# Expert weights split in place in a ring of three, with the small expert tiles spread among the big ones

## The chip, the cores and the metric

The kernel runs on one core of a Trainium2 chip. The metric is device time in microseconds (us): the median over runs of the whole kernel, lower is better.

## What is computed

One decoder layer on x of 16 sequences by 256 tokens by 256 channels, float32:

```python
x = x + window_attention(layernorm(x))           # windows of 8 tokens, 16 heads
x = x + cross_attention(layernorm(x), ctx_768)   # 77 context rows, 16 heads of 64
n = layernorm(x)                                 # mixture of 8 experts, one per token
top1 = argmax(softmax(n @ router_w + router_b))
for i in range(8):
    a, g = split(n @ w1[i] + b1[i])              # w1[i]: 256 x 2048
    y = (a * sigmoid(g)) @ w2[i] + b2[i]         # w2[i]: 1024 x 256
    out += where(top1 == i, y, 0)
x = x + out
```

The change lies in the last line's mixture of experts.

## The kernel before

**Two stages.** `trunk` (lines 143 to 1489) computes both attentions and the router, stores the tokens to HBM and scatters their numbers into one region per expert. `experts` (from line 1492) then walks over expert tiles. A tile is up to 256 rows (here called B, big) or up to 128 rows (S, small) that all go to one expert. There are always 23 tiles, 16 B and 7 S; which expert a tile belongs to is found on the chip (`locate`, line 1721), so that every tile loads its own weights by a register. `IS_BIG` (line 43) says which tile number is of which size: before, tiles 0 to 15 are B and 16 to 22 are S. Slots in the tables of experts and rows are kept apart for the two sizes (`SLOT_OF`, line 45), so the order of the tile numbers is free.

**Weights.** A tile needs three pieces of 1 MB: two halves of w1 (pieces 0 and 1) and w2 (piece 2). A product in float32 is made of three passes in a reduced format: high times high, high times low, low times high. So each piece is split. SyncE (SP) loads it into `staged` (one buffer for each piece, line 123, shared with the attention's `qkv` tile), ScalarE (ACT) rounds it into `whigh` (`high_part`, line 1884), VectorE (DVE) subtracts into `wlow` (`low_part`, line 1787). `whigh` and `wlow` have two buffers each. SP may load piece i of tile t when `w_split[i]` says that piece i of tile t-1 is split (line 1598).

**One tile on each engine.** The hidden layer of a tile is cut into four items, q = 0 to 3. On TensorE (PE), tile t of the loop (line 2036) issues: hidden item 2, down 0, hidden 3, down 1, the transposes of tile t+2's tokens, hidden items 0 and 1 of tile t+1 with down 2 and down 3 of tile t between them. For a B, an item is 24 matmuls of 256 columns (line 1997) and its down part 12 (line 2030). For an S, an item is a bias matmul and 6 matmuls of 512 columns (line 2007), and its down part is 6 matmuls; before that its gated values are transposed on PE (`turn_gated`, line 2010) into the same PSUM bank, rounded by ACT (line 1913) and subtracted by DVE (`gate_low`, line 1818, tile `glow`). Because of that bank, a hidden item whose second predecessor belongs to an S waits for that predecessor's `glow`:

```python
if item >= 2 and not IS_BIG[(item - 2) // PAIRS_HID]:   # lines 1988, 1989
    pe.wait_ge(g_split, item - 1)
```

All engines work strictly in the order of their own list. DVE's list for tile t (line 1841): the gates (lines 1804, 1808) of items 2 and 3, each followed by the late `glow` of an S or the early one of a B and by one `low_part` of tile t+1; the gates of items 0 and 1 of tile t+1; then `finish` (line 1839: adds the residual, writes `ys`); then `low_part` of piece 0 of tile t+2. `finish` waits for the last down matmul and for `x2_biased`.

**Rows in and out.** GpSimd (POOL), tile t (line 1708): add b2 to the residual rows (`bias_x2`, line 1684, signals `x2_biased`), scatter the tile's `ys` with one indirect DMA for each 128 rows (line 1692) after a tiny instruction that carries the wait (line 1666), gather the rows of tile t+4 (line 1674). The gather needs the row numbers `ids_now`, which SP loads (line 1622) once the scatter of tile t has landed (`y_stored`, line 1620). POOL stands still at the gather until they are there, and `bias_x2` of tile t+1 comes behind it.

**SP's list**, tile t (line 1641): pieces 1 and 2 of tile t+2, wait for `finish` of t, biases of t+2, piece 0 of t+3, wait for `y_stored`, row numbers of t+4. At the start (lines 1625 to 1639): the three pieces of tile 0, row numbers of tiles 0 to 3, biases of tiles 0 and 1, the three pieces of tile 1, piece 0 of tile 2.

Of the kernel before, what the change touches and what calls it, by code (L numbers as in the profile page):

```python
# [25 lines left out]
P = 128  # L26
# [16 lines left out]
IS_BIG = [True] * BIG + [False] * SMALL  # L43
# [59 lines left out]
def decoder_layer(nc, x, ctx_768, w_qkv, b_qkv, w_proj, b_proj, bias_table, Wq, Wk, Wv, Wo, bo,  # L103
                  router_w, router_b, w1, b1, w2, b2, out):
    tokens = nc.dram_tensor("tokens", (B * N, 2 * C), F32, kind="Internal").ap()
    ids = nc.dram_tensor("ids", (E * REGION, 1), I32, kind="Internal").ap()
    k_cols = nc.dram_tensor("k_cols", (B, P, CH * CTX), F32, kind="Internal").ap()
    v_rows = nc.dram_tensor("v_rows", (B, CTX, INNER), F32, kind="Internal").ap()
    b1_cols = nc.dram_tensor("b1_cols", (E, P, 2 * HC), F32, kind="Internal").ap()
    b1_rows = nc.dram_tensor("b1_rows", (B1_PIECES, E * 2 * HC, P), BF16, kind="Internal").ap()  # L110

    def half_of(ap, j, half):

        rows = ap[bass.ds(j, 1)].rearrange("a (k r) c -> r (a k) c", r=WS)
        return rows[SHIFT:WS] if half == 0 else rows[0:SHIFT]

    with ExitStack() as whole:
        def keep(name, shape, dt=F32):
            return whole.enter_context(nc.sbuf_tensor(name, shape, dt))

        ident = keep("ident", [P, P])
        identb = keep("identb", [P, P], BF16)
        staged = keep("staged", [P, 3, HC * C])
        counts = keep("counts", [P, E])
        e_less_8 = keep("e_less_8", [P, E])
        xs = keep("xs", [P, 4, 2, 2 * C])
# [8 lines left out]
        w_in = [whole.enter_context(nc.semaphore(f"w_in{i}")) for i in range(3)]  # L135
        tables = unit_rows, slot_no, slot_row, region_row
        trunk(nc, x, ctx_768, w_qkv, b_qkv, w_proj, b_proj, bias_table, Wq, Wk, Wv, Wo, bo, router_w, router_b, b1,
              w1, w2, half_of, tokens, tokens_stored, ids, scattered, ident, identb, staged, w_in, counts, e_less_8, tables, xs,
              b1_cols, b1_rows, b1_stored, k_cols, v_rows, ones)
        experts(nc, w1, w2, b2, out, tokens, tokens_stored, ids, scattered, ident, staged, w_in, counts, e_less_8, tables, xs,  # L140
                b1_cols, b1_rows, b1_stored, ones)


def trunk(nc, x, ctx_768, w_qkv, b_qkv, w_proj, b_proj, bias_table, Wq, Wk, Wv, Wo, bo, router_w, router_b, b1,
          w1, w2, half_of, tokens, tokens_stored, ids, scattered, ident, identb, staged, w_in, counts, e_less_8, tables, xs,
# [5 lines left out]
    with ExitStack() as st:  # L151
# [38 lines left out]
        qkv = staged.rearrange("p i n -> p (i n)").rearrange("p (i n) -> p i n", i=WS)  # L190
# [1301 lines left out]
def experts(nc, w1, w2, b2, out, tokens, tokens_stored, ids, scattered, ident, staged, w_in, counts, e_less_8, tables, xs,  # L1492
# [5 lines left out]
    PIECES = 3  # L1498
    unit_rows, slot_no, slot_row, region_row = tables
    with ExitStack() as st:  # L1500
        def sb(name, shape, dt=F32):
            return st.enter_context(nc.sbuf_tensor(name, shape, dt))
# [24 lines left out]
        wlow = [sb(f"wlow{i}", [P, PIECES, HC * C], F32R) for i in range(2)]  # L1527
# [14 lines left out]
        located = sem("located")  # L1542
        w_high = [sem(f"w_high{i}") for i in range(PIECES)]
# [46 lines left out]
        def _(sp):  # L1590
# [4 lines left out]
            def load_piece(t, e, i, wait=True):  # L1595
                if wait:

                    sp.wait_ge(w_split[i], t)
                if i < KC:
                    src = w1[bass.ds(e, 1), i * P:(i + 1) * P, :].rearrange("a p n -> p (a n)")  # L1600
                    sp.dma_start(staged[:, i, :], src).then_inc(w_in[i], 16)  # L1601
                else:
                    src = w2[bass.ds(e, 1)].rearrange("a (k p) n -> p (a k) n", p=P)
                    sp.dma_start(staged[:, i, :].rearrange("p (k n) -> p k n", k=HC), src).then_inc(w_in[i], 16)  # L1604
# [23 lines left out]
            for i in range(PIECES):  # L1628
                load_piece(0, first, i, wait=False)
# [87 lines left out]
        def _(dve):  # L1717
# [246 lines left out]
        def _(pe):  # L1964
# [13 lines left out]
            def hidden(t, q):  # L1978

                par, item = t % 2, t * PAIRS_HID + q  # L1980
                if q == 0:
# [8 lines left out]
                if IS_BIG[t]:  # L1990
                    for c in range(PAIR):
                        for part in range(2):
                            w = part * HID + (q * PAIR + c) * P
                            passes = [(lhs[par][:, k, w:w + P], rhs[:, par, k, :]) for k in range(KC)
                                      for lhs, rhs in ((whigh, xhigh), (whigh, xlow), (wlow, xhigh))]
                            for i, (lhs, rhs) in enumerate(passes):
                                ins = mm(psH[:, q % 2 * PAIR + c, part, :], lhs, rhs, start=i == 0, stop=i == len(passes) - 1)  # L1997
                else:
                    def both(rows):
# [4 lines left out]
                    passes += [(lhs[:, par, k, 0:P], both(rhs[par][:, k, :])) for k in range(KC)  # L2004
                               for lhs, rhs in ((xhigh, whigh), (xhigh, wlow), (xlow, whigh))]
# [14 lines left out]
            def down(t, q):  # L2020
                par = t % 2
# [4 lines left out]
                for c in range(PAIR):  # L2026
                    k = q * PAIR + c
                    for half in range(halves(t)):
                        for i, (lhs, rhs) in enumerate(((ghigh, whigh), (ghigh, wlow), (glow, whigh))):
                            ins = mm(psY[:, half, 0:C], lhs[:, q, c, half * P:(half + 1) * P],  # L2030
                                     rhs[par][:, KC, k * C:(k + 1) * C],
# [45 lines left out]
```

## Time and profile before

| | us |
|---|---|
| median of 3 runs | 1222.53 (1222.27 to 1223.45) |
| span of the profiled execution, first to last instruction | 1220.4 |
| its time against the median: the span lies below it by | 2.1 |
| PE busy with matmuls, share of the span | 1090.2, 89% |
| DVE, ACT, POOL busy | 834.4, 586.6, 630.0 |
| bytes moved | 134.09 MB, 110 GB/s on average |

The times of the profile count from the first instruction. The trunk ends near 805 us; the experts' first matmul is at 836 us, tiles 0 to 15 end near 1123 us, and the S tiles fill the rest. An engine's idle time is listed with its releaser, the instruction that ended it.

### The profile page before, as it was taken

What the parts mean: (1) busy time and instruction counts of PE and PEld (TensorE: products, weight loads), DVE (VectorE), ACT (ScalarE), POOL (GpSimd) and SP (SyncE); (2) the same over time, 40 slices, a digit from 0 to 9 for tenths busy, and PEclk for the clock granted to TensorE, in tenths of its full rate; (3) what the DMA queues carried; (4) which work ended last, traced back from release to release, by engine and by line L of the source; (5) the groups of instructions that cost most, each with busy time, mean ns of one, the idle gap of its engine ahead of it and who ended that gap; (6) DMA issues with size and microseconds to landing.
All of it is one profiled execution on the core that took longest, in us unless ns stands there. A gap on an engine that the chain in (4) does not pass through costs nothing. (4 is left out here: it accounts for less than half of the span.)

```text
span 1220.4 us, 21281 instructions
## 1 busy us (share of the span) xinstructions
PE 1090.2 (89%) x7718; PEld 907.9 (74%) x7718; DVE 834.4 (68%) x1517; ACT 586.6 (48%) x1000; POOL 630.0 (52%) x526
## 2 busy tenths in 40 slices
PE   4999689999999989998999999915999999999887
PEld 2655457777777778686778888705999999998665
DVE  4699346878648877568785444444887888888674
ACT  1254433445515445423555454314766766676553
POOL 6349207667537684567584233223356655665342
PEclk9999799999999999999999999956999999999999
DMA  8533301111120101201111111036657766776771
GB/s 190 149 123 122 102 21 45 47 31 39 35 67 18 44 25 47 55 11 31 39 36 40 46 48 39 19 105 194 221 192 261 244 225 213 247 247 216 255 246 61
DMA packets 94020, 134.09 MB, mean 110 GB/s; under 512 B 40929, under 2 KB 75444, under 8 KB 88029
## 3 DMA queue, kind: packets, MB, share of 16 engines
q1 hardware_dynamic: 78813, 111.68, 29.4%
q0 software_dynamic: 15104, 21.06, 6.2%
q8 instruction: 62, 1.02, 0.4%
q14 instruction: 41, 0.34, 0.1%
HBM read 111.50 MB, written 23.91 MB: 111 GB/s over the span
## 5 line engine op out<-in xcount | busy, mean ns | idle before, releaser
L1884 ACT ACTIVATE whigh<-staged 128x2048 fp32r<-128x2048 f32 x69 | 132.5, 1920 | 66.6 <-DMA staged<-in_L_ffn_w 66.4
L1787 DVE TENSOR_TENSOR wlow<-staged,whigh 128x2048 fp32r<-128x2048 f32 x69 | 157.8, 2286 | 7.3 <-ACT whigh L1884 7.3
L1997 PE MATMUL psH<-xhigh,whigh 128*128 128x256 f32 x512 | 145.5, 284 | 3.0 <-DVE wlow L1787 1.5
L1997 PE MATMUL psH<-xlow,whigh 128*128 128x256 f32 x512 | 143.8, 281 | 0.0
L1997 PE MATMUL psH<-xhigh,wlow 128*128 128x256 f32 x512 | 143.7, 281 | 0.0
L1394 PEld LDWEIGHTS psD<-vo,pT 128*128 128x128 f32 x1024 | 123.9, 192 | 24.2 <-issue 20.5
L1394 PE MATMUL psD<-vo,pT 128*128 128x128 f32 x1024 | 134.1, 278 | 6.9 <-issue 5.2
L1666 POOL TENSOR_TENSOR idle<-e_less 128x1 f32<-128x1 f32 x42 | 50.5, 1202 | 172.5 <-DMA ids_now<-ids 101.0
L748 ACT ACTIVATE pT<-psA 77x512 f32<-77x512 f32 x128 | 75.9, 593 | 70.4 <-PE psA L1376 67.9
L704 ACT ACTIVATE o2T<-psA 128x512 f32<-128x512 f32 x64 | 38.2, 597 | 141.8 <-PE psA L1404 141.2
L476 POOL TENSOR_TENSOR ve<-mv,eps 128x2 f32<-128x2 f32 x32 | 6.2, 193 | 190.5 <-DVE mv L988 120.3
L1997 PEld LDWEIGHTS psH<-xhigh,whigh 128*128 128x128 f32 x512 | 97.8, 191 | 3.8 <-DVE xlow L1793 1.8
L1997 PEld LDWEIGHTS psH<-xlow,whigh 128*128 128x128 f32 x512 | 97.2, 190 | 0.0
L1997 PEld LDWEIGHTS psH<-xhigh,wlow 128*128 128x128 f32 x512 | 97.1, 190 | 0.0
L2030 PE MATMUL psY<-whigh,ghigh 128*128 128x256 f32 x312 | 90.0, 289 | 1.3 <-DVE ys L1839 1.2
L1158 PE MATMUL psW<-wqkv,xnT 128*128 128x512 f32 (+1 forms) x256 | 89.4, 493 | 1.6 <-ACT xnT L611 1.6
L2030 PE MATMUL psY<-wlow,ghigh 128*128 128x256 f32 x312 | 87.0, 279 | 0.0
L2030 PE MATMUL psY<-whigh,glow 128*128 128x256 f32 x312 | 87.0, 279 | 0.0
L902 DVE TENSOR_REDUCE nm<-psD 128x4 bf16<-128x308 f32 x128 | 61.2, 478 | 33.4 <-PE psD L1264 29.4
L1368 PE MATMUL psA<-qT,kT 64*77 64x256 f32 x512 | 75.0, 388 | 0.0
L1692 POOL DMA_INDIRECT out<-ys,ids_now x39 | 69.5, 1782 | 9.2 <-issue 9.0
L1900 ACT ACTIVATE sig<-psH,b1s 128x256 f32<-128x256 f32 x128 | 53.4, 468 | 40.1 <-PE psH L1997 39.9
(268 smaller groups left out, 2858.2 us busy)
## 6 DMA issues: line engine op xcount, KB each, us to landing
staged<-in_L_ffn_w SPq DMA_DIRECT2D x69, 1024.0 KB, 5.4
tokens<-out_rows POOLq DMA_DIRECT2D x32, 256.0 KB, 6.4
kT<-k_cols SPq DMA_DIRECT2D x16, 308.0 KB, 2.9
vo<-v_rows SPq DMA_DIRECT2D x16, 308.0 KB
xb<-in_x SPq DMA_DIRECT2D x32, 128.0 KB
b2s<-in_L_ffn_b SPq DMA_DIRECT2D x23, 128.0 KB
k_cols<-qT SPq DMA_DIRECT2D x4, 616.0 KB
v_rows<-pT SPq DMA_DIRECT2D x4, 616.0 KB
```

The source lines that it names most:

```text
L748: then(act, nc.scalar.activation(pT[0:CTX, u % 4, :], ps[0:CTX, :], ACT.Exp, scale=D2 ** -0.5), a_done, value)
L902: then(dve, nc.vector.tensor_reduce(nm[:, t, 4 * m:4 * m + 4], ps[:, 0:4 * CTX].rearrange("p (h k) -> p h k", h=4), axis=X, op=ALU.max, ne ...
L1158: ins = mm(dst, xnT[:, c, i, :], wqkv[:, c, cols], start=c == 0, stop=c == KC - 1)
L1368: mm(ps[0:CTX, i * N:(i + 1) * N], kT[rows, 2 * w + i, :], qT[rows, 2 * w + i, :], start=True, stop=False)
L1394: ins = mm(ps[:, m * P:(m + 1) * P], pT[:, (2 * w + m % 2) % 4, (m // 2) * N + t * P:(m // 2) * N + (t + 1) * P], vo[:, 4 * w + m, :], sta ...
L1666: nc.gpsimd.tensor_tensor(idle[:, i:i + 1], e_less_8[:, 0:1], e_less_8[:, 0:1], ALU.add)
L1692: nc.gpsimd.indirect_dma_start(out=out.rearrange("b n c -> (b n) c"), out_offset=bass.IndirectOffsetOnAxis(ap=ids_now[:, slot, half:half + ...
L1787: tt(wlow[par][:, i, :], staged[:, i, :], whigh[par][:, i, :].bitcast(F32), ALU.subtract)\
L1884: nc.scalar.activation(whigh[par][:, i, :], staged[:, i, :], ACT.Copy).then_inc(w_high[i], 1)
L1900: ins = nc.scalar.activation(sig[:, q % 2, c, :], psH[:, q % 2 * PAIR + c, 1, :], ACT.Sigmoid, bias=b1s[:, t % 2, k:k + 1])
L1997: ins = mm(psH[:, q % 2 * PAIR + c, part, :], lhs, rhs, start=i == 0, stop=i == len(passes) - 1)
L2030: ins = mm(psY[:, half, 0:C], lhs[:, q, c, half * P:(half + 1) * P], rhs[par][:, KC, k * C:(k + 1) * C], start=k == 0 and i == 0, stop=k = ...
```

## The change

`IS_BIG` becomes B B and then seven times B B S, so the S tiles are numbers 4, 7, 10, 13, 16, 19 and 22. `staged` goes; `qkv` gets a buffer of its own in the trunk. A ring of three buffers `wraw` takes the loads, each with its own semaphore, and `wlow` lies at the same addresses: DVE writes the low part over the raw weights. `whigh` stays at two. A load may now start when PE has done with the tile three before: for w1, all its hidden items (`h_full`), for w2, its last down matmul (`y_full`). SP's order changes: at the start, the weights of tile 1 wait until the token rows of tile 0 have landed, and both w1 pieces of tile 2 follow; in tile t, w2 of t+2 and both w1 pieces of t+3 come first, and no weights are loaded between the biases and the row numbers.

```diff
-IS_BIG = [True] * BIG + [False] * SMALL
+IS_BIG = [True, True] + [True, True, False] * SMALL
...
-        staged = keep("staged", [P, 3, HC * C])
...
-        qkv = staged.rearrange("p i n -> p (i n)").rearrange("p (i n) -> p i n", i=WS)
+        qkv = sb("qkv", [P, WS, 3 * C])
...
-        wlow = [sb(f"wlow{i}", [P, PIECES, HC * C], F32R) for i in range(2)]
+        with ExitStack() as same:
+            wraw = [same.enter_context(nc.sbuf_tensor(f"wraw{i}", [P, PIECES, HC * C], F32)) for i in range(WDEPTH)]
+        wlow = [sb(f"wlow{i}", [P, PIECES, HC * C], F32R) for i in range(WDEPTH)]
...
-            def load_piece(t, e, i, wait=True):
-                if wait:
-
-                    sp.wait_ge(w_split[i], t)
+            def load_piece(t, e, i):
+
+                k = t % WDEPTH
+                if t >= WDEPTH and i < KC:
+                    sp.wait_ge(h_full, (t - WDEPTH) * PAIRS_HID + PAIRS_HID)
+                elif t >= WDEPTH:
+                    sp.wait_ge(y_full, t - WDEPTH + 1)
...
             load_bias(0, first)
             load_bias(1, second)
+            sp.wait_ge(xs_in[0], gathered(0))
             for i in range(PIECES):
                 load_piece(1, second, i)
-            load_piece(2, expert(2), 0)
+            third = expert(2)
+            for i in range(KC):
+                load_piece(2, third, i)
 
             def tile(t, slot, par):
                 if exists(t + 2):
                     e = expert(t + 2)
-                    load_piece(t + 2, e, 1)
                     load_piece(t + 2, e, KC)
+                if exists(t + 3):
+                    later = expert(t + 3)
+                    for i in range(KC):
+                        load_piece(t + 3, later, i)
                 sp.wait_ge(y_done, t + 2)
                 if exists(t + 2):
                     load_bias(t + 2, e)
-                if exists(t + 3):
-                    load_piece(t + 3, expert(t + 3), 0)
...
-                tt(wlow[par][:, i, :], staged[:, i, :], whigh[par][:, i, :].bitcast(F32), ALU.subtract)\
+                k = t % WDEPTH
+                tt(wlow[k][:, i, :], wraw[k][:, i, :], whigh[par][:, i, :].bitcast(F32), ALU.subtract)\
...
-                act.wait_ge(w_in[i], 16 * (t + 1))
-                nc.scalar.activation(whigh[par][:, i, :], staged[:, i, :], ACT.Copy).then_inc(w_high[i], 1)
+                k = t % WDEPTH
+                act.wait_ge(w_in[i][k], 16 * (t // WDEPTH + 1))
+                nc.scalar.activation(whigh[par][:, i, :], wraw[k][:, i, :], ACT.Copy).then_inc(w_high[i], 1)
```

The matmuls take `wlow[t % 3]` in place of `wlow[t % 2]`; nothing else of them changes.

## Rows read from the trace of the kernel before

**Rows 1.** The page's busy tenths of PE in 40 equal slices.

```profile
PE   4999689999999989998999999915999999999887
```

**Rows 2.** Windows, S stage: PE, PEld, DVE, ACT, POOL busy (count), clock, DMA, GB/s.

```profile
1180.00:1200.00 20.00, 17.11 (x91) 12.74 (x90) 16.47 (x20) 12.92 (x18) 11.19 (x7) 1.00 0.75 254
```

**Rows 3.** Waits, 830 to 1221 us: total us, times, longest us.

```profile
ACT whigh L1884 <- DMA staged<-in_L_ffn_w: 44.0, 31, 2.7
...
PE psH L2007 <- DVE glow L1818: 13.7, 24, 1.9
...
PE psY L2030 <- DVE ys L1839: 1.2, 2, 0.6
```

**Rows 4.** Timeline of PE, last down matmul of tiles 11, 14, 15: start, us.

```profile
1056.00 0.28 PE L2030 MATMUL psY<-whigh,glow 128*128 128x256 f32 x1
...
1107.28 0.28 PE L2030 MATMUL psY<-whigh,glow 128*128 128x256 f32 x1
...
1122.59 0.28 PE L2030 MATMUL psY<-whigh,glow 128*128 128x256 f32 x1
```

**Rows 5.** Timeline of PE: first matmuls (L2007) of three S items, one transpose; brackets: idle.

```profile
1126.80 0.37 PE L2007 MATMUL psH<-b1r,ones 3*128 3x512 bf16 x1 [1.10 <-DVE glow L1818]
...
1141.59 0.37 PE L2007 MATMUL psH<-b1r,ones 3*128 3x512 bf16 x1 [1.95 <-DVE glow L1818]
...
1154.62 0.38 PE L2016 MATMUL psH<-ident,gated 128*128 128x128 f32 x2
...
1156.13 0.37 PE L2007 MATMUL psH<-b1r,ones 3*128 3x512 bf16 x1 [0.43 <-DVE glow L1818]
```

**Rows 6.** Windows (columns as in rows 2): clock below full, and at full.

```profile
1142.00:1147.00 5.00, 5.00 (x19) 3.87 (x20) 4.06 (x4) 2.63 (x3) 0.00 (x0) 0.66 0.50 193
157.00:159.00 2.00, 0.32 (x3) 0.13 (x2) 0.65 (x2) 0.34 (x1) 1.25 (x1) 1.00 0.28 84
```

**Rows 7.** Timeline of POOL and PE at the experts' start.

```profile
828.76 1.02 POOL L1674 DMA_INDIRECT xs<-tokens,ids_now  x1 [0.31 <-issue]
...
835.99 1.12 PE L1974 MATMUL psT<-ident,xs 128*128 128x128 f32 x4 [33.27 <-DMA xs<-tokens,ids_now]
```

**Rows 8.** Line 1674, issue to landing of one gather: issued 831.40, then 834.79.

```profile
DMA to landing us min/median/max: 5.9/5.9/5.9
...
DMA to landing us min/median/max: 3.5/3.5/3.5
```

**Rows 9.** Timeline of DVE: finish of tile 11; finish of tile 15 and after it.

```profile
1056.68 0.69 DVE L1839 TENSOR_TENSOR ys<-psY,xs 128x512 f32<-128x512 f32 x1
...
1122.90 0.69 DVE L1839 TENSOR_TENSOR ys<-psY,xs 128x512 f32<-128x512 f32 x1 [0.41 <-PE psY L2030]
1123.51 2.28 DVE L1787 TENSOR_TENSOR wlow<-staged,whigh 128x2048 fp32r<-128x2048 f32 x1
...
1126.24 0.41 DVE L1818 TENSOR_TENSOR glow<-psH,ghigh 128x256 fp32r<-128x256 f32 x1
```

**Rows 10.** Timeline of PE, ACT, DVE: end of a B item, sigmoids, gates, next work.

```profile
1114.32 0.28 PE L2030 MATMUL psY<-whigh,ghigh 128*128 128x256 f32 x1
...
1114.52 0.84 ACT L1900 ACTIVATE sig<-psH,b1s 128x256 f32<-128x256 f32 x2 [0.30 <-PE psH L1997]
...
1115.39 0.88 DVE L1804 SCALAR_TENSOR_TENSOR gated<-psH,b1s,sig 128x256 f32<-128x256 f32 x2
1116.19 2.28 DVE L1787 TENSOR_TENSOR wlow<-staged,whigh 128x2048 fp32r<-128x2048 f32 x1
```

**Rows 11.** Timeline of POOL, from finish to the next bias: slowest and fastest of 12.

```profile
901.99 2.17 POOL L1666 TENSOR_TENSOR idle<-e_less 128x1 f32<-128x1 f32 x1 [0.86 <-DVE ys L1839]
...
918.48 1.29 POOL L1684 TENSOR_TENSOR xs<-xs,b2s 128x512 f32<-128x512 f32 x1
...
953.82 2.17 POOL L1666 TENSOR_TENSOR idle<-e_less 128x1 f32<-128x1 f32 x1 [0.86 <-DVE ys L1839]
...
967.58 1.30 POOL L1684 TENSOR_TENSOR xs<-xs,b2s 128x512 f32<-128x512 f32 x1
```

More of the change, by code:

```diff
@@ L134, in decoder_layer @@
         scattered = [whole.enter_context(nc.semaphore(f"scattered{i}")) for i in range(2)]
-        w_in = [whole.enter_context(nc.semaphore(f"w_in{i}")) for i in range(3)]
         tables = unit_rows, slot_no, slot_row, region_row
         trunk(nc, x, ctx_768, w_qkv, b_qkv, w_proj, b_proj, bias_table, Wq, Wk, Wv, Wo, bo, router_w, router_b, b1,
-              w1, w2, half_of, tokens, tokens_stored, ids, scattered, ident, identb, staged, w_in, counts, e_less_8, tables, xs,
+              w1, w2, half_of, tokens, tokens_stored, ids, scattered, ident, identb, counts, e_less_8, tables, xs,
               b1_cols, b1_rows, b1_stored, k_cols, v_rows, ones)
-        experts(nc, w1, w2, b2, out, tokens, tokens_stored, ids, scattered, ident, staged, w_in, counts, e_less_8, tables, xs,
+        experts(nc, w1, w2, b2, out, tokens, tokens_stored, ids, scattered, ident, counts, e_less_8, tables, xs,
                 b1_cols, b1_rows, b1_stored, ones)
 def trunk(nc, x, ctx_768, w_qkv, b_qkv, w_proj, b_proj, bias_table, Wq, Wk, Wv, Wo, bo, router_w, router_b, b1,
-          w1, w2, half_of, tokens, tokens_stored, ids, scattered, ident, identb, staged, w_in, counts, e_less_8, tables, xs,
+          w1, w2, half_of, tokens, tokens_stored, ids, scattered, ident, identb, counts, e_less_8, tables, xs,
           b1_cols, b1_rows, b1_stored, k_cols, v_rows, ones):
@@ L1489, in _, with experts @@
             turn(NG - 1, False)
-def experts(nc, w1, w2, b2, out, tokens, tokens_stored, ids, scattered, ident, staged, w_in, counts, e_less_8, tables, xs,
+def experts(nc, w1, w2, b2, out, tokens, tokens_stored, ids, scattered, ident, counts, e_less_8, tables, xs,
             b1_cols, b1_rows, b1_stored, ones):
@@ L1498, in experts @@
     PIECES = 3
+    WDEPTH = 3
     unit_rows, slot_no, slot_row, region_row = tables
@@ L1542, in experts @@
         located = sem("located")
+        w_in = [[sem(f"w_in{i}_{k}") for k in range(WDEPTH)] for i in range(PIECES)]
         w_high = [sem(f"w_high{i}") for i in range(PIECES)]
@@ L1593, in expert @@
                 return sp.value_load(tile_ei[0:1, slot:slot + 1], min_val=0, max_val=E - 1)
-            def load_piece(t, e, i, wait=True):
-                if wait:
-                    sp.wait_ge(w_split[i], t)
+            def load_piece(t, e, i):
[4 more added lines that the diff above has]
+                    sp.wait_ge(y_full, t - WDEPTH + 1)
                 if i < KC:
                     src = w1[bass.ds(e, 1), i * P:(i + 1) * P, :].rearrange("a p n -> p (a n)")
-                    sp.dma_start(staged[:, i, :], src).then_inc(w_in[i], 16)
+                    sp.dma_start(wraw[k][:, i, :], src).then_inc(w_in[i][k], 16)
                 else:
                     src = w2[bass.ds(e, 1)].rearrange("a (k p) n -> p (a k) n", p=P)
-                    sp.dma_start(staged[:, i, :].rearrange("p (k n) -> p k n", k=HC), src).then_inc(w_in[i], 16)
+                    sp.dma_start(wraw[k][:, i, :].rearrange("p (k n) -> p k n", k=HC), src).then_inc(w_in[i][k], 16)
             def load_bias(t, e):
@@ L1628, in _ @@
             for i in range(PIECES):
-                load_piece(0, first, i, wait=False)
+                load_piece(0, first, i)
             sp.wait_ge(located, 2)
@@ L1980, in hidden @@
                 par, item = t % 2, t * PAIRS_HID + q
+                high, low = whigh[par], wlow[t % WDEPTH]
                 if q == 0:
@@ L1993, in hidden @@
                             w = part * HID + (q * PAIR + c) * P
-                            passes = [(lhs[par][:, k, w:w + P], rhs[:, par, k, :]) for k in range(KC)
-                                      for lhs, rhs in ((whigh, xhigh), (whigh, xlow), (wlow, xhigh))]
+                            passes = [(lhs[:, k, w:w + P], rhs[:, par, k, :]) for k in range(KC)
+                                      for lhs, rhs in ((high, xhigh), (high, xlow), (low, xhigh))]
                             for i, (lhs, rhs) in enumerate(passes):
@@ L2003, in hidden @@
                     passes = [(ones[0:B1_PIECES, :], both(b1r[0:B1_PIECES, par, :]))]
-                    passes += [(lhs[:, par, k, 0:P], both(rhs[par][:, k, :])) for k in range(KC)
-                               for lhs, rhs in ((xhigh, whigh), (xhigh, wlow), (xlow, whigh))]
+                    passes += [(lhs[:, par, k, 0:P], both(rhs[:, k, :])) for k in range(KC)
+                               for lhs, rhs in ((xhigh, high), (xhigh, low), (xlow, high))]
                     for i, (lhs, rhs) in enumerate(passes):
@@ L2020, in down @@
             def down(t, q):
-                par = t % 2
+                high, low = whigh[t % 2], wlow[t % WDEPTH]
                 pe.wait_ge(g_split, t * PAIRS_HID + q + 1)
@@ L2028, in down @@
                     for half in range(halves(t)):
-                        for i, (lhs, rhs) in enumerate(((ghigh, whigh), (ghigh, wlow), (glow, whigh))):
+                        for i, (lhs, rhs) in enumerate(((ghigh, high), (ghigh, low), (glow, high))):
                             ins = mm(psY[:, half, 0:C], lhs[:, q, c, half * P:(half + 1) * P],
-                                     rhs[par][:, KC, k * C:(k + 1) * C],
+                                     rhs[:, KC, k * C:(k + 1) * C],
                                      start=k == 0 and i == 0, stop=k == HC - 1 and i == 2)
```

## The prediction

> **What bounds the kernel now.** I read the page's slices first, because a stage's limit shows there. PE is at nine tenths or more through the B tiles and falls to eight in the last slices, the S tiles [rows 1]. A window inside the S stage says who is short: PE is busy 17.11 of 20 us, DVE 16.47, ACT 12.92, and the DMA engines 0.75 of the time; nobody is full [rows 2]. So a chain bounds that stage, and the list of waits names it: PE idles 13.7 us in 24 places for `glow`, while ACT's 44.0 us of waiting for weights hardly reaches PE; in the B tiles PE loses 1.2 us in two places, where `finish` came late [rows 3].
>
> Next I read PE's clock of work. From the last down matmul of tile 11 to that of tile 14, three B tiles, 51.28 us pass, 17.1 a tile [rows 4]. Tile 15 takes 15.31, since PE works on two short items of an S in it. Within the S stage each item's first matmul stands behind the `glow` of the item before the last, 0.43 us as a rule [rows 5]. Two costs stand out there. The last item of the first S after a B waited 1.10. And one item waited 1.95, behind a late load; right after it the clock was on average 0.66 over 5 us, that is, partly at the lower of its two levels, which cost 0.34 times 5, 1.7 us [rows 6]. A stretch of two us with 1.68 idle elsewhere left it at 1.00.
>
> At the start, PE's first transposes wait for the gathered rows of tile 0 until 835.99 [rows 7]. The second half of that gather was issued at 828.76, when SP's list had already put two pieces of tile 1's weights, 2 MB, into its queue.
>
> **The change, part by part.**
>
> *Start.* SP's new wait keeps tile 1's weights back until those rows have landed. A gather issued into that traffic took 5.9 us, one issued after it 3.5 [rows 8]. 828.76 plus 3.5 is 832.3, against 835.99: 3.6 us gained. The bounds are 0 (something else is late) and 3.7; the nearest rows are the gathers themselves, so I take 3.6. Behind SP's wait stand five loads of weights, and nothing else. ACT asks for the first of them only after tile 0's first item, its sigmoids and its gates, so PE's work on that item covers the delay. If that cover were gone, tile 1 would wait for the 3.6 us by which these loads start later, and the gain would be used up.
>
> The Trainium skill (DMA: Bandwidth & Descriptors, § Queues, rings and completion order) says that every DMA engine takes turns between queues, packet by packet. Its fit in § Anatomy of one DMA — SWDGE (gpsimd) path, 2 us plus bytes over 436 GB/s, makes 1.2 us of the 0.5 MB, so sharing would cost only about that, and the gain would be an estimated 1.2 and the sum 2.4 higher. The gather's rows [rows 7, 8] show more than that and decide.
>
> *Loads.* The ring lets every load start when PE has left the buffer, a tile or more before ACT needs it. ACT's waits for weights should go. In the B tiles that buys nothing, PE has no hole there. In the S stage it removes what exceeds 0.43 in a few of the 24 waits; these are in the 13.7. Splitting itself is as before, three pieces a tile on ACT and DVE; writing in place reads and writes as many bytes, so I cost it at nothing, on DVE's own durations. SP's waits for `h_full` and `y_full` come after its wait for the scatter of the tile before, later than what they ask for. The three loads now go out together, after the row numbers; the biases of the tile after next queue behind what is left of them, with half a tile to spare.
>
> *The order.* PE's work is the same 23 tiles; only its holes change. I follow one B, B, S, B.
>
> Behind the second B comes `finish`, then a `low_part`, then the gate and the `glow` of the S's item 1, for which its item 3 waits. At tile 15 this ran 1122.90, 1123.51, 1126.24, and PE went on at 1126.80 [rows 9], the 1.10 us above. It now happens at each S. Last time no `low_part` follows (no tile 23), so I count six times 1.10 and once 0.43: 7.0.
>
> From S to B a new hole arises, that no row shows: item 1 of the B waits for `glow` of the S's item 3, which stands on DVE behind the gates of the B's item 0. After a B item ends on PE, the sigmoids start 0.20 later (1114.32 to 1114.52), the gates at 1115.39, DVE's next work at 1116.19, 1.87 in all [rows 10]. A small `glow` started there lets PE go 0.56 later (1126.24 to 1126.80): 2.43. PE meanwhile has a transpose and a small down part, 1156.13 less 0.43 less 1154.62, 1.08. The hole is 1.35, six times: 8.1. Bounds: 0.43, as between two S, and 2.0, if ACT is busy when the sigmoids are due.
>
> Then POOL. From the start of its wait instruction after a `finish` to the end of the next `bias_x2`, with two scatters and two gathers, it takes 15.1 at the fastest (953.82 to 968.88) and 17.8 at the slowest (901.99 to 919.77) of twelve [rows 11]. Between two B this hides under 17.1. But the second B of each triple takes PE only 15.31, and POOL then gathers a B for four tiles on. `finish` of the first B, with a B behind it, starts 0.68 after its last down matmul (1056.00 to 1056.68), lasts 0.69 and hands over to POOL; so `finish` of the second can start at 0.68 + 0.69 + 15.1, 16.5, where PE would allow 15.31 + 0.31 (1122.59 to 1122.90), 15.6 [rows 4, 9, 11]. It is 0.9 late at the fastest loop, 3.6 at the slowest, 0 if the scatter returns sooner than in any row. I take 1.2, near the fastest, as no load is queued any more between the biases and the row numbers. This lateness goes through the same chain into the S's item 3: six times, 7.2. (In the last triple there is nothing to gather.)
>
> The hole before item 3 is then 2.3 us, longer than the 1.95 after which the clock fell, at 1.7 us a time [rows 6]. I count two of six: 3.4; bounds 0 and 10.2.
>
> *Sum.* New holes: 7.0 + 8.1 + 7.2 + 3.4 = 25.7. They replace 13.7 and 1.7 of clock, 15.4. With the start, -3.6, and the two late finishes, -1.2, the change is +25.7 - 15.4 - 4.8 = +5.5. The profiled span, 1220.4, lies 2.1 under the median; that part stays, so 1222.5 + 5.5 = **1228.0**.
>
> **Rivals.** *POOL is in time* (the side of faster): the scatter's landing and the row numbers come quicker without a load in their way, `finish` is never late, the holes stay at 1.1 and the clock at full. 7.0 + 8.1 - 15.4 - 4.8 = -5.1: 1217.4. For it: in twelve rows the loop varies by 2.7, so traffic matters. Against: even the fastest is 0.9 too long. It decides at a loop of 14.2 us.
>
> *Late, but the clock holds*: 5.5 - 3.4 = +2.1: 1224.6, within a measurement of no change. For it: only one such hole in the S stage lowered the clock, and the new ones have a full B before and behind.
>
> *The S tiles run at PE's pace*: with the loads early, and a B on each side, ACT and DVE find time and no hole is left: -15.4 - 4.8 = -20.2, 1202.3. For it: DVE has spare time over a triple. Against: the 0.43 recurs where no load was late, so the chain and not the load makes it, and DVE's order is unchanged.
>
> *The ring does not overlap as written* (the two allocations fall apart): no time changes by that, so it is no case of its own.
>
> **How the numbers follow.** Chances: forecast 0.43, POOL in time 0.26, late with a full clock 0.22, PE's pace 0.09. The forecast's own range goes from 1225 to 1238 (all six clock drops, and POOL later than 1.2). The range for eight in ten leaves out PE's pace and the top: 1214 to 1236. 0.2%, 2.4 us, is about what a measurement can tell from no change. Faster by more: 0.35; within: 0.22; slower: 0.43.
>
> **What would show it.** Right: first transposes near 832.3; ACT's wait for weights near zero; before an S's item 3 an idle of about 2.3 us and before item 1 of the B behind an S about 1.35, both released by `glow`; `finish` of the second B standing about a us after its last matmul, released by POOL; the clock lower after some of these. Wrong: if these holes are absent or 0.43, or if POOL's loop falls under 14.2 us, the kernel is faster; if the holes are there and the clock stays full everywhere, it is the third case. If the start does not move, the gather was held by something other than the weights.

## The result, and the profile after

The kernel after took 1229.36 us (median of 4 runs, 1228.03 to 1229.99); the kernel before took 1222.99 beside it. The ratio is 1.0054, 95% interval 1.0037 to 1.0072: slower by half a per cent. The profiled execution has a span of 1227.9 us with a mean granted clock of 0.970, against 1220.4 and 0.975 before; the spans differ by 7.5.

The page's slices of PE first, to set beside [rows 1]:

```profile
PE   4999689999999999998999999808999898999998
```

The row of eights at the end has turned into nines, with single eights inside the stage of the experts, around the second and third S tile. (The 0 lies in PE's wait before that stage.)

Then the waits, as for [rows 3]. The kernel after, waits from 830 to 1228 us (who waits, for whom: total us, times, longest):

```profile
PE psH L2019 <- DVE glow L1828: 10.7, 7, 1.9
...
PE psH L2009 <- DVE glow L1828: 8.0, 6, 1.3
PE psH L2009 <- DVE wlow L1797: 1.9, 2, 1.6
...
PE psY L2042 <- DVE ys L1849: 1.2, 2, 1.0
```

The first line (L2019 is the S's hidden item) stood at 13.7 us in 24 places before and is now 10.7 in 7: fewer holes, each longer. The second (L2009, a B's item) is new: six holes behind the six S that have a B after them. Of the wait for `wlow`, 1.6 belongs to the start and 0.3 is new. No line of ACT waiting for weights is left, where [rows 3] had 44.0 us.

The timeline of PE shows the places (start, length; in brackets the idle time before and its releaser). First the transposes of tile 0, then three S items with a B item behind each of the first two (the line of 966.53 is the S's first down part, which waits for `finish` of the B before it):

```profile
831.73 1.11 PE L1985 MATMUL psT<-ident,xs 128*128 128x128 f32 x4 [28.72 <-DMA xs<-tokens,ids_now]
...
915.87 0.58 PE L2019 MATMUL psH<-b1r,ones 3*128 3x512 bf16 x1 [1.92 <-DVE glow L1828]
927.24 0.35 PE L2009 MATMUL psH<-xhigh,whigh 128*128 128x256 f32 x1 [1.33 <-DVE glow L1828]
...
966.53 0.35 PE L2042 MATMUL psY<-whigh,ghigh 128*128 128x256 f32 x1 [0.98 <-DVE ys L1849]
969.39 0.37 PE L2019 MATMUL psH<-b1r,ones 3*128 3x512 bf16 x1 [1.92 <-DVE glow L1828]
979.29 0.36 PE L2009 MATMUL psH<-xhigh,whigh 128*128 128x256 f32 x1 [1.33 <-DVE glow L1828]
...
1121.53 0.37 PE L2019 MATMUL psH<-b1r,ones 3*128 3x512 bf16 x1 [1.54 <-DVE glow L1828]
```

The pattern comes six times. The hole before the S's item 3 is 1.92, 1.92, 1.92, 1.49, 1.54 and 1.42, and 0.43 at the last S, which no B follows. The hole before item 1 of the B is 1.33 each time. The transposes at the start come at 831.73; [rows 7] had 835.99.

The hole of 1.33 from ACT's and DVE's side, timeline of the kernel after from 924.8 us on:

```profile
924.82 0.38 PE L2028 MATMUL psH<-ident,gated 128*128 128x128 f32 x2
...
925.01 0.84 ACT L1911 ACTIVATE sig<-psH,b1s 128x256 f32<-128x256 f32 x2 [4.86 <-PE psH L2009]
...
925.74 0.38 ACT L1924 ACTIVATE ghigh<-psH 128x256 fp32r<-128x256 f32 x1
925.88 0.88 DVE L1814 SCALAR_TENSOR_TENSOR gated<-psH,b1s,sig 128x256 f32<-128x256 f32 x2 [3.08 <-ACT sig L1911]
...
926.68 0.41 DVE L1828 TENSOR_TENSOR glow<-psH,ghigh 128x256 fp32r<-128x256 f32 x1
```

The S's last gated values are turned by PE at 924.82, but their rounding on ACT stands behind the B's sigmoids, and their subtraction on DVE behind the B's gates. PE goes on 0.56 after the start of `glow`, at 927.24, as the prediction had read from [rows 9].

POOL's timeline, from the wait after the first B's `finish` to the bias of the second, and the next wait:

```profile
896.98 2.17 POOL L1675 TENSOR_TENSOR idle<-e_less 128x1 f32<-128x1 f32 x1 [0.86 <-DVE ys L1849]
...
907.66 0.19 POOL L1675 TENSOR_TENSOR idle<-e_less 128x1 f32<-128x1 f32 x1 [4.11 <-DMA ids_now<-ids]
...
910.78 1.29 POOL L1693 TENSOR_TENSOR xs<-xs,b2s 128x512 f32<-128x512 f32 x1
912.94 2.17 POOL L1675 TENSOR_TENSOR idle<-e_less 128x1 f32<-128x1 f32 x1 [0.86 <-DVE ys L1849]
```

This loop takes 15.1 us (896.98 to 912.07), and `finish` follows it at once, so that POOL idles only 0.86 between the bias and its next work: `finish` had waited for POOL. Over the six triples the loop is 15.1, 16.7, 15.9, 15.1, 15.1 and 15.1; the fastest of [rows 11] was 15.1 as well.

Last the windows behind the first, second, fifth and sixth of these S holes (columns as in [rows 2]; the clock is the last but two):

```profile
916.00:922.00 6.00, 6.00 (x21) 4.94 (x21) 4.16 (x4) 0.77 (x2) 2.48 (x2) 0.50 0.53 200
...
970.00:973.00 3.00, 3.00 (x12) 2.43 (x11) 1.86 (x2) 0.77 (x2) 2.19 (x1) 0.55 0.61 229
1122.00:1125.00 3.00, 3.00 (x19) 2.49 (x20) 2.64 (x4) 0.66 (x2) 2.19 (x1) 1.00 0.85 320
1171.00:1174.00 3.00, 3.00 (x20) 2.50 (x19) 2.64 (x4) 0.66 (x2) 2.25 (x2) 1.00 0.94 363
```

A clock of 0.50 is the lower level, 1.2 GHz. It fell within two us of the end of the first four holes (1023 to 1028 us has 0.81, 1074 to 1080 has 0.82) and stayed at 2.4 GHz behind the last two, of 1.54 and 1.42. What that costs I take from the distance between one S's item 3 and the next. It is 53.52, 51.16, 50.50, 50.48 and 49.10 us; less the idle time inside, 49.29, 47.74, 47.68, 47.61, and 46.35 for the one without a drop. So the four drops cost 2.9, 1.4, 1.3 and 1.3: 6.9 us.

The balance: 10.7 + 8.0 + 1.2 + 0.3 + 6.9 = 27.1 new, 13.7 + 1.7 + 1.2 = 16.6 gone, and 4.3 gained at the start: +6.2 of the 7.5 by which the spans differ. The 1.3 left over I can't assign to a row.

### The profile page after: what moved, and what is told of

Read it like the earlier page. It is cut to its first block and busy times, and to the rows that moved or that the text cites. A ratio compares the mean times of both kernels' runs of the same rounds, so it can differ in the third digit from the quotient of the medians.

```text
span 1227.9 us, 21275 instructions
## 1 busy us (share of the span) xinstructions
PE 1096.8 (89%) x7718; PEld 913.3 (74%) x7718; DVE 829.2 (68%) x1517; ACT 585.7 (48%) x1000; POOL 630.2 (51%) x526
## 5 line engine op out<-in xcount | busy, mean ns | idle before, releaser
L1797 DVE TENSOR_TENSOR wlow<-wraw,whigh 128x2048 fp32r<-128x2048 f32 x69 | 159.0, 2304 | 6.2 <-ACT whigh L1895 6.2
L2009 PE MATMUL psH<-xhigh,whigh 128*128 128x256 f32 x512 | 145.9, 285 | 11.4 <-DVE glow L1828 8.0
L1675 POOL TENSOR_TENSOR idle<-e_less 128x1 f32<-128x1 f32 x42 | 58.6, 1394 | 181.5 <-DVE ys L1849 98.1
L2009 PE MATMUL psH<-xlow,whigh 128*128 128x256 f32 x512 | 143.5, 280 | 0.0
L2009 PE MATMUL psH<-xhigh,wlow 128*128 128x256 f32 x512 | 143.4, 280 | 0.0
L1895 ACT ACTIVATE whigh<-wraw 128x2048 fp32r<-128x2048 f32 x69 | 132.4, 1919 | 21.5 <-DMA wraw<-in_L_ffn_w 21.4
L2009 PEld LDWEIGHTS psH<-xhigh,whigh 128*128 128x128 f32 x512 | 98.0, 191 | 13.9 <-DVE gated L1814 9.3
L2009 PEld LDWEIGHTS psH<-xlow,whigh 128*128 128x128 f32 x512 | 97.3, 190 | 0.0
L2009 PEld LDWEIGHTS psH<-xhigh,wlow 128*128 128x128 f32 x512 | 97.0, 189 | 0.0
L1156 PE MATMUL psW<-wqkv,xnT 128*128 128x512 f32 (+1 forms) x256 | 88.6, 489 | 1.6 <-ACT xnT L609 1.6
L1814 DVE SCALAR_TENSOR_TENSOR gated<-psH,b1s,sig 128x256 f32<-128x256 f32 x128 | 55.9, 478 | 46.5 <-ACT sig L1911 46.1
```

Source lines behind the costliest of these rows:

```text
L1156: ins = mm(dst, xnT[:, c, i, :], wqkv[:, c, cols], start=c == 0, stop=c == KC - 1)
L1675: nc.gpsimd.tensor_tensor(idle[:, i:i + 1], e_less_8[:, 0:1], e_less_8[:, 0:1], ALU.add)
L1797: tt(wlow[k][:, i, :], wraw[k][:, i, :], whigh[par][:, i, :].bitcast(F32), ALU.subtract)\
L1814: ins = nc.vector.scalar_tensor_tensor(gated[:, q % 2, c, :], psH[:, q % 2 * PAIR + c, 0, :], b1s[:, par, q * PAIR + c:q * PAIR + c + 1], ...
L1895: nc.scalar.activation(whigh[par][:, i, :], wraw[k][:, i, :], ACT.Copy).then_inc(w_high[i], 1)
```

## The experiments

All ratios are to the kernel before on the same chip; the kernel after stands at 1.0054.

### Which part does what

**no_start_wait** takes SP's wait for the first gathered rows out of the kernel after.

```diff
-            sp.wait_ge(xs_in[0], gathered(0))
```

> The changed kernel without SP's wait for tile 0's rows at the start. Theory that the first gather stood behind tile 1's weights: PE's first transposes 3.7 us later, 1233. Theory that the gather was held by something else: the start as in the changed kernel, 1229.

1233.21 us, ratio 1.0092 (1.0070 to 1.0114). The timeline of PE in this kernel:

```profile
837.47 1.12 PE L1984 MATMUL psT<-ident,xs 128*128 128x128 f32 x4 [32.77 <-DMA xs<-tokens,ids_now]
```

From the issue of tile 0's second gather (829.87) to the transposes it is 7.60 us here; with the wait, 3.57 in the kernel after (828.16 to 831.73) and 3.67 in ring_alone; 7.23 in the kernel before. The wait is worth some 4 us, and it is the weights sent out ahead of the gather that hold it.

**ring_alone** is the kernel after in the old order, **order_alone** the kernel before in the new one.

```diff
# ring_alone, against the kernel after
-IS_BIG = [True, True] + [True, True, False] * SMALL
+IS_BIG = [True] * BIG + [False] * SMALL
# order_alone, against the kernel before
-IS_BIG = [True] * BIG + [False] * SMALL
+IS_BIG = [True, True] + [True, True, False] * SMALL
```

> The ring and the new order of SP's list, but the tiles in the old order (16 B, then 7 S). Holes theory (the cost comes from the B and S boundaries, the gain from the start): PE's first transposes about 3.7 us earlier, in the S stage 24 waits of 0.43 and one of 1.10, 11 us in place of 13.7, no clock drop (1.7), no late finish among the B tiles (1.2): 1213, between 1211 and 1217. Ring theory (three loads sent out together slow POOL's loop and the row numbers, so the ring itself costs): 1223 or more, with finish late among the B tiles.

> The kernel before with only the tile order changed. Holes theory: the holes of the changed kernel (10.7 us before an S's item 3, 8.0 before item 1 of the B behind it, about four drops of the clock) without its gain at the start: 1233, between 1230 and 1238. Ring theory: the order costs nothing by itself, 1223 or less.

ring_alone: 1218.09 us, ratio 0.9957 (0.9939 to 0.9974). order_alone: 1241.51 us, ratio 1.0154 (1.0128 to 1.0180). Waits of ring_alone, and one of its S items in PE's timeline:

```profile
PE psH L2019 <- DVE glow L1828: 9.7, 21, 1.5
PE psH L2019 <- DMA b1r<-b_rows: 5.0, 3, 2.2
...
1184.05 0.37 PE L2019 MATMUL psH<-b1r,ones 3*128 3x512 bf16 x1 [2.24 <-DMA b1r<-b_rows]
```

Waits of order_alone:

```profile
PE psH L2007 <- DVE glow L1818: 11.2, 7, 1.9
...
PE psH L1997 <- DVE glow L1818: 8.4, 7, 1.4
...
PE psY L2030 <- DVE ys L1839: 2.5, 3, 1.0
```

So the two halves of the change pull apart: the ring gains 0.4%, 3.6 of its 5 us at the start (3.67 in place of 7.23), and the order loses 1.5%. The holes belong to the order, with the ring or without. Both figures are off from what was expected, though. The ring gave less because a wait came up that the S stage of the kernel before does not have: `b1r`, the biases, which are sent out behind 3 MB of weights. The order alone lost more, and its mean clock was 0.963, where the kernel after has 0.970. The sum of the two, +1.1%, is more than the +0.5% of both together. Of the 12.8 us between the spans of order_alone (1240.7) and the kernel after, 6.1 are the start (837.79 against 831.73) and 2.2 these waits. The rest I put down to the lower clock: five drops behind its S tiles, two of them double, where the kernel after has four, one of them double, and a longer stretch at the lower level at its start.

### The four terms behind the new order

**early_bias** lets POOL add b2 for the next tile ahead of its gather, so that `finish` need not wait for the row numbers. Its tiny wait instructions write to a column each, which makes the `idle` tile larger.

```diff
-        idle = sb("idle3", [P, 2])
+        idle = sb("idle3", [P, 2 * NT + DEPTH])
...
-                    carry_waits(0)
+                    carry_waits(t)
...
-                carry_waits(1)
+                carry_waits(NT + t)
...
-                bias_x2(t, slot)
                 scatter(t, slot)
+                if exists(t + 1):
+                    bias_x2(t + 1, (t + 1) % DEPTH)
                 if exists(t + 4):
                     gather(t + 4, slot)
...
+            bias_x2(0, 0)
             tiles(tile)
```

> The changed kernel, with POOL adding b2 for tile t+1 before it waits for the row numbers of tile t+4. Holes theory: finish of the second B is never late, the hole before an S's item 3 shrinks to about 1.1 us, PE no longer waits for finish; 11.9 us of holes become 7, and if the clock no longer drops after holes of 1.1, another 8.5 go: 1216, or 1224 if the clock drops all the same. If POOL's loop is not the cause of the long holes: 1229 as now.

1226.16 us, ratio 1.0028 (1.0013 to 1.0044). The trace shows what was expected: holes before item 3 of 0.92, no wait for `ys`, no drop of the clock behind the S tiles. The time does not: some 10 us of the expected gain are missing. The B tiles are slower. From one item's first matmul to that of the down part behind it, every B item takes 2.84 us or more; in the kernels before and after, in ring_alone and in order_alone it is a repeating mix of 2.73 and 2.83. Nothing in the edit touches PE, except that the larger idle tile moves the tiles allocated behind it.

**pad_only** is the kernel after with the larger idle tile and nothing else; **early_bias2** is early_bias with that tile at the end of SBUF, so that no other one moves.

```diff
# pad_only, against the kernel after
-        idle = sb("idle3", [P, 2])
+        idle = sb("idle3", [P, 2 * NT + DEPTH])
# early_bias2, against early_bias
-        idle = sb("idle3", [P, 2 * NT + DEPTH])
+        idle_old = sb("idle3", [P, 2])
...
         ys = sb("ys", [P, 2, 2, C])
+        idle = sb("idle_wide", [P, 2 * NT + DEPTH])
```

> The kernel after, with only POOL's idle tile made as large as in early_bias (50 columns instead of 2), so that every tile behind it in SBUF (ids_now, xhigh, xlow, sig, gated, ghigh, glow, ys) lies 192 bytes further. In early_bias every B item took PE 2.84 us or more, where all the other kernels show a repeating mix of 2.73 and 2.83. Theory that the shifted addresses cost this: the same 2.84 everywhere and transposes of 0.45 instead of 0.14, some 0.16 us an item over 64 items: about 1239 against 1229 for the kernel after. Rival, that the pace came from POOL's new order or from something else in that run: 1229, and the mix of 2.73 and 2.83 as before.

> early_bias again (POOL adds b2 for the next tile ahead of its gather), with the wide idle tile at the end of SBUF, so that no other address differs from the kernel after. Theory (the lateness of POOL and the clock drops that follow it cost what the trace of after shows, and early_bias lost it again through its addresses): holes before an S's item 3 of 0.92, no wait for ys, no drop of the clock: 4.8 + 1.2 + 8.5 less than 1229.4, about 1215. Rival, that POOL's new order itself slows PE: 1226, as early_bias, with B items of 2.84 or more.

pad_only: 1231.28 us, ratio 1.0075 (1.0051 to 1.0098). early_bias2: 1221.71 us, ratio 1.0005 (0.9992 to 1.0017). Two B tiles between S tiles, groups of PE by line (count, busy us, mean ns of one). The kernel after, 1130.5 to 1170:

```profile
L2009 PE MATMUL psH<-xlow,whigh 128*128 128x256 f32 x56 | 15.6, 279 | 0.0
```

pad_only, 1134 to 1174:

```profile
L2009 PE MATMUL psH<-xlow,whigh 128*128 128x256 f32 x56 | 15.8, 282 | 0.0
```

early_bias has 281 in such a stretch, early_bias2 has 279. The same matmul takes longer when the tiles lie 192 bytes further, and in pad_only all the 54 B items that their down part follows directly take 2.84 to 2.93, where in early_bias2 there is the mix again. So the address theory holds for the pace. For the time it was too large: pad_only should have lost 10 us to the kernel after and lost 2.6, which the two intervals can't tell from nothing. Slower B tiles leave POOL more time, and with that it fits that the holes before item 3 fell to 1.24 and 1.25 in the last three triples and the wait for `ys` to 0.2. And early_bias2 did not come to 1215: its waits show where the next one stood.

```profile
PE psT L1989 <- DMA xs<-tokens,ids_now: 31.7, 5, 29.4
...
PE psH L2013 <- DVE glow L1832: 8.0, 6, 1.3
...
PE psH L2023 <- DVE glow L1832: 5.9, 7, 0.9
PE psH L2013 <- DVE wlow L1801: 3.3, 7, 1.5
```

2.3 us of new waits for gathered rows (31.7 less the start) and 1.8 for `wlow` (3.3 less the start), of which the kernel after has 0.3 as well. A B's rows, gathered under the three loads, take 7.9 us from issue to landing in the median over this kernel's loop, at most 9.6; the kernel after has 7.5 and 9.2, the kernel before 6.7 and 7.8. Against the kernel after, early_bias2 gains 0.5%, 6 us. POOL's lateness (10.7 less 5.9, and 1.2 of waits for `ys`) and the 6.9 of clock behind it make 12.9; less 3.8 for what was late next, 9.1 should have come. The 3 between I can't assign.

**filled_holes** puts 20 matmuls that nobody reads ahead of the S's item 3.

```diff
+        psZ = st.enter_context(nc.psum_tensor("psZ", [P, 512], F32))
...
+                if not IS_BIG[t] and exists(t + 1):
+                    for _ in range(20):
+                        mm(psZ[:, 0:P], ones[:], ones[:], start=True, stop=True)
```

> The kernel after, with 20 extra bf16 matmuls of 128 columns that nobody reads (into a spare PSUM bank) ahead of the S's item 3, where PE waits 1.4 to 1.9 us; the output does not change. They fill the hole and cost nothing as long as they are shorter than it. Theory (the clock falls because PE stands idle there): no half-level stretches behind the S tiles, 8.5 us of clock back: about 1221. Rival (the clock falls for another reason, the two holes together or the mix of matmuls): the drops stay, 1229 or a little more.

1220.76 us, ratio 0.9993 (0.9978 to 1.0008). Windows of this kernel right behind its first two S holes:

```profile
915.00:921.00 6.00, 5.85 (x41) 5.13 (x42) 5.15 (x4) 0.86 (x3) 2.76 (x2) 1.00 0.55 206
...
964.50:967.50 3.00, 3.00 (x20) 2.49 (x19) 2.63 (x4) 0.66 (x2) 2.28 (x2) 1.00 0.66 253
```

The clock stays at 2.4 GHz behind every S tile that a B follows, and the kernel is 0.6% faster than the one after, 7.5 us, with no useful work moved. So the clock falls because PE stands idle before item 3. What the drops cost can't be read off this run alone: without them POOL's loop takes 15.1 in all six triples, and the 1.2 us of waits for `ys` are gone too. From tile 0's transposes to the last matmul the two profiles differ by 9.8 us; the 6.9 that the distances between the S tiles gave has room in that, but is not all of it.

**glow_first** lets ACT round and DVE subtract the S's last values ahead of the B's sigmoids and gates.

```diff
-                    gate(t + 1, 0)
                     late_low(t + 1, 0)
+                    gate(t + 1, 0)
...
-                    sigmoids(t + 1, 0)
                     late_high(t + 1, 0)
+                    sigmoids(t + 1, 0)
```

> The kernel after, with one change at the border from an S to a B: ACT rounds and DVE subtracts the S's last gated values before, not behind, the sigmoids and gates of the B's item 0. Theory (this hole is DVE's and ACT's order and nothing else): the six holes of 1.33 before item 1 of the B fall to about 0.1, the holes before the S's item 3 stay as they are (1.4 to 1.9), and 7 to 8 us are gained: 1221.5. If the shorter idle in all also spares the drops of the clock, up to 8.5 more: 1213. Rival (the gates of the B's item 0 come later and take its place, as item 2 needs them): the hole moves to item 2, 1229.

1220.51 us, ratio 0.9992 (0.9978 to 1.0006). Waits of this kernel:

```profile
PE psH L2019 <- DVE glow L1828: 10.4, 7, 1.9
...
PE psH L2009 <- DVE glow L1828: 1.9, 6, 0.3
```

The holes before item 1 fall from 8.0 to 1.9 us and the ones before item 3 stay: the order on two engines made them. Three drops of the clock are left behind the S tiles in place of four, none of them double, so the gain of 7.6 us (0.62%) holds a share of clock as well.

### Can one have both?

**ring_bias** is ring_alone with one of the three loads behind the biases.

```diff
                     later = expert(t + 3)
-                    for i in range(KC):
-                        load_piece(t + 3, later, i)
+                    load_piece(t + 3, later, 0)
                 sp.wait_ge(y_done, t + 2)
                 if exists(t + 2):
                     load_bias(t + 2, e)
+                if exists(t + 3):
+                    load_piece(t + 3, later, 1)
```

> ring_alone (the ring of three with the S tiles at the end) with one load moved: of the three loads that SP sends together in tile t, the second half of w1 for tile t+3 goes out behind the biases of tile t+2 and not ahead of them. Theory (in ring_alone the S items wait up to 2.2 us for b1r because 3 MB of weights are queued ahead of the biases): the waits of 5.0 us for b1r go, and so does the one drop of the clock behind them; 5 to 6 us less than ring_alone: ratio about 0.991 to before, 1212. Rival (the biases are late because SP itself comes late, held by the scatter of the tile before): the waits for b1r stay, ratio 0.996, 1218.

1224.04 us, ratio 0.9997 (0.9985 to 1.0009): 0.4% slower than ring_alone. Its waits:

```profile
POOL idle L1676 <- DMA ids_now<-ids: 102.9, 19, 9.8
...
PE psH L2020 <- DVE glow L1829: 13.7, 22, 1.9
...
PE psY L2043 <- DVE ys L1850: 1.1, 1, 1.1
```

The waits for `b1r` are gone, as the theory had it. But the load now lies in front of the row numbers: POOL's wait for them grows from 88.6 us in ring_alone to 102.9, `finish` comes late, and the wait for `glow` is back at the 13.7 us of [rows 3], with three drops of the clock in the S stage where ring_alone had one. Neither theory had this outcome.

**ring_glow** is ring_bias with the late values first everywhere, as in glow_first but at all four items; **ring_late** is the same on ring_alone.

> ring_bias, and every late rounding and subtraction of an S item's gated values goes ahead of the sigmoids and gates that it stood behind, on ACT and on DVE, everywhere. Theory (the 0.43 us that PE waits at nearly each S item are ACT's and DVE's order): they fall to about 0.1, 20 times, 6 to 7 us less than ring_bias: 1206. Rival (the chain through the transpose is what takes the time, or the gates that now come later hold PE in its place): no change, 1212.

> ring_alone (old order, ring of three, all three loads ahead of the biases), with the late values of the S items ahead of the sigmoids and gates everywhere, as in ring_glow. Theory (in ring_bias the moved load came to lie in front of the row numbers, which made finish late and gave back what the biases had cost; ring_alone's order is the better one, and the late values are worth 2 us wherever they are): the waits for b1r of 5 us or a little more stay, the holes of 0.43 are 0.32, ratio to before about 0.994, 1216. Rival (the S stage then runs into the biases, which land at a time set by the loads): the 2 us turn into longer waits for b1r, ratio 0.996, 1218.

ring_glow: 1222.12 us, ratio 0.9977 (0.9965 to 0.9989). ring_late: 1217.81 us, ratio 0.9963 (0.9949 to 0.9977). The holes of 0.43 become 0.32, not 0.1: ACT's and DVE's order is the small part of them, the rest is the chain itself. On ring_bias that brings 0.2%, with intervals that just overlap; on ring_alone it brings nothing that shows, since the waits for `b1r` grow from 5.0 to 6.5 us and the clock falls twice where it fell once: the rival.

**mix_all** joins, in the new order, early_bias2, the late values first everywhere, and in front of an S the `low_part` of piece 0 ahead of `finish`.

```diff
                         low_tokens(t + 2, par)
+                        if not IS_BIG[t + 1]:
+                            low_part(t + 2, par, 0)
...
                 finish(t, slot)
-                if exists(t + 2):
+                if exists(t + 2) and IS_BIG[t + 1]:
                     low_part(t + 2, par, 0)
```

> The new order with all that the other runs point to: POOL's bias ahead of its gather and the wide idle tile at the end of SBUF (early_bias2), the S's late values ahead of the gates everywhere (glow_first, in all places), and in front of an S the low part of piece 0 moved ahead of finish into DVE's idle stretch. Theory (the holes are made by the order on ACT, DVE and POOL, and can be taken away one by one): holes before item 1 of the B 0.3 and before item 3 of the S under 0.5, no drop of the clock, 9 us less than early_bias2: ratio about 0.993, 1213. Rival (in early_bias2 the gathered rows land only 10 us after their issue, under three loads, and a PE that comes earlier just waits longer for them): the holes shrink and waits for xs of 1 to 2 us each take their place, ratio 0.998, 1219. As the kernel is to have the better of both orders, ring_glow and this one are compared.

1223.00 us, ratio 0.9986 (0.9975 to 0.9997). Its waits:

```profile
PE psT L1991 <- DMA xs<-tokens,ids_now: 35.4, 7, 30.0
...
PE psH L2025 <- DVE glow L1832: 5.7, 13, 0.6
...
PE psH L2015 <- DVE glow L1832: 1.9, 6, 0.3
```

The holes of the order are down from 18.7 to 7.6 us and the clock stays up, but PE now waits 5.4 us for gathered rows. The rival was nearer: 0.7% better than the kernel after, and 0.3% behind the old order with the ring. ring_alone, 0.43% faster than the kernel before and with an interval clear of 1, is the best version found, beside ring_late, which can't be told from it.

## Why the prediction was right, and where it was not

The forecast of 1228.0 and its sign came out, because the mechanism did: the B around an S makes holes at both borders, they are longer than the 0.43 that they replace, and the clock falls behind some of them. But the sum is better than its terms. By step:

- *Start, -3.6* (835.99 less 832.3 is 3.7). Measured -4.3 in the transposes' time; from the second gather's issue it is 7.23 before and 3.57 after, 3.7 us. no_start_wait shows the wait as the cause. The Trainium skill (DMA: Bandwidth & Descriptors, § Anatomy of one DMA — SWDGE (gpsimd) path) counts 2 us plus the bytes over 436 GB/s for one DMA; that the weights would hold the gather for the 1.2 us of its bytes was the prediction's estimate from it. These runs show 3.7 to 4.0, and the measurement decides.
- *Loads.* ACT's waits for weights went, as said, and bought nothing in the B tiles. That the biases behind the three loads have "half a tile to spare" was wrong where one S follows another: 5.0 us of waits for `b1r` in ring_alone. In the new order a B follows every S and the wait does not show, so the step failed without harm to the forecast.
- *Hole before item 1 of the B, six times 1.35.* Measured 1.33 each, 8.0 in all against 8.1. glow_first shows that the order on ACT and DVE makes it.
- *Hole before the S's item 3, 7.0, and POOL's lateness, 7.2.* The mechanism holds: early_bias2 takes POOL's wait away, and the holes fall to 0.9. The size was too large: 10.7 and the 1.2 of waits for `ys` make 11.9, not 14.2. Two terms were off. With `finish` on time the hole is 0.9 and not 1.10, and 5.9 stand in early_bias2 in place of 7.0. And PE takes longer over the second B than the 15.31 of tile 15, so that the same loop makes `finish` less late. The last down matmuls of the first and second B of the fourth triple, and the second's `finish`:

```profile
1050.86 0.28 PE L2042 MATMUL psY<-whigh,glow 128*128 128x256 f32 x1
1066.45 0.28 PE L2042 MATMUL psY<-whigh,glow 128*128 128x256 f32 x1
1067.35 0.69 DVE L1849 TENSOR_TENSOR ys<-psY,xs 128x512 f32<-128x512 f32 x1 [1.04 <-PE psY L2042]
```

  PE takes 15.59 here, and 15.5 to 15.6 in all six triples. `finish` starts 0.90 after the last matmul, which is 0.6 later than the 0.31 it needs; the prediction had 0.9 for this loop of 15.1. Over the six triples it is 0.5 to 2.2 late, and PE idles 11.9 - 5.9 = 6.0 for it, not 7.2. The reason given for taking a value near the fastest loop, that no load lies between the biases and the row numbers, is not what does it: order_alone has the old loads, and its six loops take 14.9 to 16.0, 15.4 in the mean against 15.5 here.
- *Clock, 3.4.* This was the term too small: 6.9, four drops and not two, the first of them twice as long. The hole of 2.3 that the prediction built on did not come, since a part of the lateness shows as the wait for `ys` ahead of it: no hole before item 3 is longer than 1.92, and the clock fell behind one of 1.49. filled_holes shows that the idle stretch sets the drops off; their size rests on the distances.
- *Gone, 15.4 and 1.2.* As read: 13.7, 1.7 and the two late finishes; the latter came back in other places.

The two wrong sizes, 2.3 too much for the holes before item 3 and 3.5 too little for the clock, nearly cancel, and that the total came out so near is luck to this extent. Of the rivals, "POOL in time" fell with the loop from the first B's `finish`, which never came below 15.0 us in the six triples, "late, but the clock holds" with the windows at 0.50, and "the S tiles run at PE's pace" with the holes. filled_holes and early_bias2, both with a full clock behind the S tiles, stand at 0.9993 and 1.0005 to the kernel before: so the new order can be brought back to no change, and the loss is these terms. What the new order could gain over the ring in the old order stayed out of reach in the runs made.

## What to carry to other kernels

When small work is put between large work, look at both borders on each engine's own list: what stood behind equals now stands behind something longer (a gate of 0.42 us for an S, of 0.88 for a B), and one line moved up (the late values ahead of the gates) was worth 7.6 us. The queue had no free place here: a load moved out of the way of the biases came to lie before the row numbers, and that cost as much. And price an idle stretch of PE by what the clock does behind it too, since here that came to nearly as much as the stretches at one border.

## What the runs showed of the hardware that was not expected

- The granted clock fell to 1.2 GHz within two us behind idle stretches of 1.92 and 1.49 us in an otherwise busy PE, and held behind others of 1.54 and 1.42. In glow_first it fell behind one of 1.48 and held behind one of 1.92. With the same place filled by matmuls that nobody reads it never fell there. So the length of one stretch doesn't decide alone; what else does stayed open.
- Moving tiles by 192 bytes in SBUF changed PE's pace: 279 to 282 ns for a matmul of 256 columns as the profile gives it, and 2.84 us or more an item where it was 2.73 or 2.83. Which of the eight tiles matters wasn't tried. An edit that adds a small tile is therefore no neutral edit; at the end of SBUF it was.
- Gathers of the same size landed 3.5 us after their issue with a quiet queue, 7.5 in the median under three loads of 1 MB, and up to 9.9 in mix_all. PE waits 5.4 us for them there, nearly as much as the 7.6 that it still waits for `glow`.
